# One value-block load moved to ScalarE's DMA queue, and SyncE's later loads held until a key block has landed

## What was changed

The load of part 2 (256 KB) goes from SyncE's queue to ScalarE's, behind part 1. SyncE issues x of the first sequence, then parts 0, 3 and 4, and then waits until part 4 has landed. Its other seven loads (part 5, x of the second sequence, parts 6 and 7, `w_out`, `small`, and the rest of the constants) keep their order and come behind that wait. Nothing else is changed.

```diff
             sp.dma_start(x[:, 0, :, :], a["x"][0].rearrange("(t p) d -> p t d", p=P)).then_inc(x_loaded[0], 16)
 
-            for i in (0, 2, 3, 4, 5):
+            for i in (0, 3, 4):
                 cols = W_PARTS[i][1]
                 sp.dma_start(raw[:, cols], a["w_qkv"][:, cols]).then_inc(w_loaded[i], 16)
+            sp.wait_ge(w_loaded[4], 16)
+            cols = W_PARTS[5][1]
+            sp.dma_start(raw[:, cols], a["w_qkv"][:, cols]).then_inc(w_loaded[5], 16)
             sp.dma_start(x[:, 1, :, :], a["x"][1].rearrange("(t p) d -> p t d", p=P)).then_inc(x_loaded[1], 16)
             for i in (6, 7):
                 cols = W_PARTS[i][1]
...
             act.dma_start(const[:, 0:CONST_FIRST], a["const"][:, 0:CONST_FIRST]).then_inc(const_loaded, 16)
             act.dma_start(raw[:, INNER:INNER + P], a["w_qkv"][:, INNER:INNER + P]).then_inc(w_loaded[1], 16)
+            act.dma_start(raw[:, W_PARTS[2][1]], a["w_qkv"][:, W_PARTS[2][1]]).then_inc(w_loaded[2], 16)
             yT_hi(0, 0)
             qk_hi(0)
             w_hi(2)
```

## What the kernel has to compute

```python
x = x + _layernorm(_L0_attn_ref(_layernorm(x), w_qkv, w_out, b_out))   # this step's loads are changed
x = x + _layernorm(_L0_ffn_ref(...))    # 8 experts, top 2, and a shared one
x = x + _layernorm(_L1_attn_ref(...))   # gated linear attention
x = x + _layernorm(_L1_ffn_ref(...))    # 16 experts, top 2 of 2 groups, and a shared one

def _L0_attn_ref(x, w_qkv, w_out, b_out):      # w_qkv: 128 x 3072, w_out: 1024 x 128
    q, k, v = jnp.split(x @ w_qkv, 3, axis=-1) # 16 heads of 64
    attn = softmax(einsum('bhid,bhjd->bhij', q, k) * 64 ** -0.5)
    return einsum('bhij,bhjd->bhid', attn, v) ... @ w_out + b_out
```

## The kernel as it stood

| | |
|---|---|
| Time, median of 3 | 181.81 us (181.36 to 182.47) |
| The profiled execution's own time | 181.2 us |
| Its span (slowest core) | 179.4 us; the eight cores 178.6 to 179.4 |
| PE (TensorE) busy | 166.2 us, 93% of the span |
| DVE (VectorE) busy | 157.6 us, 88% |
| ACT (ScalarE) busy | 118.0 us, 66% |
| POOL (GpSimd) busy | 103.3 us, 58% |
| DMA | 8.98 MB, mean 50 GB/s |
| Share of the chain that ended last | PE 70%, DVE 11%, ACT 5%, DMA 4% |

### Profiler output for the unedited kernel

One profiled execution on the slowest core, in us unless ns is written; L12 is line 12 of the kernel. 1 busy time (PEld: TensorE's weight loads), 2 busy tenths in 40 slices (PEclk: granted clock), 3 DMA queues, 4 the chain that ended last, 5 costly groups with the idle time before them and its releaser, 6 DMA issues.

```text
span 179.4 us, 4074 instructions; the slowest of 8 cores (178.6 to 179.4 us)
## 1 busy us (share of the span) xinstructions
PE 166.2 (93%) x1306; PEld 141.8 (79%) x1306; DVE 157.6 (88%) x492; ACT 118.0 (66%) x314; POOL 103.3 (58%) x137
## 2 busy tenths in 40 slices
PE   7789999999999999998999999999799898899980
PEld 6558868787798787797899999999557377889970
DVE  1389999989999999889669898999999969789995
ACT  2248999879958999993643464586123029999830
POOL 1227978987799756973436404760740724754761
PEclk9999999999999999999999999999999999999998
DMA  4896403034343001200000000000000000000002
GB/s 98 163 337 234 136 4 132 7 130 126 120 152 103 34 0 25 112 0 0 4 0 0 5 0 0 2 4 0 0 0 4 2 0 0 4 0 0 2 5 59
DMA packets 4165, 8.98 MB, mean 50 GB/s; under 512 B 432, under 2 KB 2096, under 8 KB 4144
## 3 DMA queue, kind: packets, MB, share of 16 engines
q1 hardware_dynamic: 3568, 8.45, 15.4%
q10 hardware_dynamic: 576, 0.26, 0.5%
HBM read 8.45 MB, written 0.26 MB: 49 GB/s over the span
## 4 chain that ended last, share of the span: by engine, by line
PE 70%; DVE 11%; ACT 5%; DMA 4%; issue 4%; POOL 2%; SPq 0%; POOLq 0%; DVEq 0%
PE bank L178 19%; PE bank L173 11%; PE bank L574 9%; PE bank L561 8%; PE bank L543 7%; PE bank L661 5%; DMA raw<-in_w_qkv 4%; PE bank L669 3%; PE bank L717 2%; ACT b_part L1091 1%; DVE stats L1556 1%; ACT L1081 1%; ACT silu L1081 1%; DVE kv L1929 1%; PE bank L647 1%
## 5 line engine op out<-in xcount | busy, mean ns | idle before, releaser
L1405 POOL TENSOR_SCALAR probs<-probs,inv_sum 128x256 f32<-128x256 f32 x60 | 31.2, 537 | 9.0 <-DVE inv_sum L1677 9.0
L173 PE MATMUL bank<-yT_hi,up_hi 128*128 128x256 f32 x108 | 31.6, 293 | 0.9 <-DVE h L1853 0.7
L1043 ACT ACTIVATE probs<-bank,neg_max 128x256 f32<-128x256 f32 x64 | 30.1, 487 | 3.2 <-DVE neg_max L1672 2.9
L178 PE MATMUL bank<-yT_lo,up_hi 128*128 128x256 f32 x108 | 30.2, 280 | 0.6 <-DVE yT_lo L1586 0.6
L178 PE MATMUL bank<-yT_hi,up_lo 128*128 128x256 f32 x108 | 30.1, 279 | 0.0
L1424 POOL TENSOR_TENSOR hw_lo<-h,hw_hi 128x512 fp32r<-128x512 f32 (+1 forms) x16 | 18.1, 1144 | 10.8 <-ACT hw_hi L1156 7.0
L173 PEld LDWEIGHTS bank<-yT_hi,up_hi 128*128 128x128 f32 x108 | 20.3, 188 | 2.2 <-DVE h L1853 0.9
L1672 DVE TENSOR_REDUCE neg_max<-bank 128x2 f32<-128x512 f32 x32 | 21.4, 676 | 0.0
L178 PEld LDWEIGHTS bank<-yT_lo,up_hi 128*128 128x128 f32 x108 | 20.3, 188 | 0.8 <-DVE yT_lo L1586 0.8
L178 PEld LDWEIGHTS bank<-yT_hi,up_lo 128*128 128x128 f32 x108 | 20.3, 188 | 0.0
L1379 POOL TENSOR_TENSOR rstd_branch<-var_eps,const 128x2 f32<-128x2 f32 x8 | 6.2, 776 | 22.7 <-DVE var_eps L1565 22.7
(11 more groups left out here) (218 smaller groups left out, 501.8 us busy)
## 6 DMA issues: line engine op xcount, KB each, us to landing
raw<-in_w SPq DMA_DIRECT2D x9, 576.0 KB, 4.0
raw<-in_w_qkv SPq DMA_DIRECT2D x4, 256.0 KB, 8.2
raw<-in_w_out SPq DMA_DIRECT2D x1, 512.0 KB, 8.5
small<-in_small SPq DMA_DIRECT2D x1, 431.0 KB, 8.6
raw<-in_w_qkv SPq DMA_DIRECT2D x2, 192.0 KB, 8.0
const<-in_const SPq DMA_DIRECT2D x1, 269.0 KB, 8.6
x<-in_x SPq DMA_DIRECT2D x2, 128.0 KB, 5.6
out<-x SPq DMA_DIRECT2D x2, 64.0 KB, 1.6
```

The lines of the kernel that those rows point to most:

```text
L173: pe.matmul(out, wh, xh, start=start, stop=False)
L178: ins = pe.matmul(out, lhs, rhs, start=False, stop=(stop and i == 1))
L1043: ins = act.activation(probs[:, u % 4, q * N:(q + 1) * N], at("score", u)[:, q * N:(q + 1) * N], ACT.Exp, bias=neg_max[:, u % 4, q:q + 1], ...
L1405: ins = pool.tensor_scalar(v, v, inv_sum[:, u % 4, q:q + 1], 1.0, ALU.mult, ALU.mult)
```

## A guess before measuring

The prediction took the string of weight splits feeding TensorE at the kernel's start as the bound. An earlier value block gains 0.4 to 0.55 us, a late query block may take back a few tenths: about 0.4 off 181.8, so 181.4 us, range 180.3 to 183.0.

## Timing with the edit

Change in run time: +1.9%.

The changed kernel takes 185.16 us (median of 6 runs, 184.35 to 185.79), the kernel before 181.78 us (181.36 to 182.47). The ratio is 1.0186, 95% interval 1.0155 to 1.0217: slower by 1.9%, or 3.4 us. The profiled execution took 184.35 us, the shortest of the six. Its slowest core is core 5, span 182.6 us at a mean granted clock of 0.989; in the five others the slowest core had 183.2 to 184.0 us. In the profile before, the slowest was core 6 with 179.4 us, and core 5 had 179.0.

What follows compares the result with a forecast made beforehand.

Steps and rivals of the forecast that it cites:

- The gain: Kernel start: value block lands before about 9.0 us, when ScalarE is free; TensorE moves up 0.4 to 0.55 us.
- the two stalls: Kernel start: TensorE's waits for VectorE's splits, 0.17 us for wq_lo and 0.23 us for wk_lo, counted as removable.
- The step that failed: Behind the hold: part 6, issued near 9 us, needs 1.9 us for 0.64 MB plus start-up, landing between 11.5 and 13.
- the backlog: Loads queued ahead of part 6 before the change: said to account for most of its 8.2 us from issue to landing.
- The way to the other side: Blocks stay at 163 GB/s, part 6 lands 1.5 to 2 us late, scores wait: 183.2 us; slower by over 1%: 0.12.
- The rest is needed later: Held loads other than the second large query block: claimed to be needed later than it; no size given.

## Review

### Why the prediction was wrong

**The main cause.** The hold keeps SyncE from issuing its seven later loads, the second batch, until 8.40 us, where the kernel before had issued the weight blocks among them (parts 5, 6 and 7) from 3 to 6 us. The second large query block (part 6) took 5.9 us from issue to landing, so it came at 15.1 us on the slowest core where ScalarE wanted it at 12.5, and TensorE idled 2.00 us. The slower clock that TensorE was then granted cost about 1.1 us more. With the hold alone the kernel took 185.24 us, as much as with the whole change (185.16); with only `w_out`, `small` and the constants held it took 182.08, and with the hold ending at 3.85 us also 182.08; the value block's move alone took 182.08 too.

**The gain was one core's, not the kernel's.** The prediction said that the value block would land before ScalarE is free, which would be worth 0.4 to 0.55 us. It landed at 7.8 to 8.4 us, and no core waited for it. The size was right for core 6, the only one that had waited: before, it took 8.61 us from ScalarE's first `yT_hi` to TensorE's scores of the second pair, the seven others 8.16 or 8.17, so the wait cost 0.44 us; with the change core 6 took 8.17 too. But the other cores had spans of up to 179.3 us against its 179.4, so in that execution the kernel had 0.1 us to gain. Of the two stalls counted into the gain, the 0.23 us for `wk_lo` was none of it: it stands on all eight cores, before and after. And what kept the block in time was the hold: on ScalarE's queue without it the block took 6.7 to 8.6 us to land where it had taken 4.8 to 7.9, and four cores waited 0.3 to 0.9 us for it; with the hold and without the move it took 5.0 to 6.0.

**The step that failed: how long a load takes once the queue is empty.** The prediction took 0.64 MB up to and with the second large query block (part 6), at 337 GB/s 1.9 us, and some start-up: landing between 11.5 and 13 us, roughly in time. Measured from issue, part 6 took 5.9 us (9.24 to 15.1), and over the eight cores ScalarE began its split between 13.8 and 15.5 us. Two things were wrong in that term. First, the rate: 167 GB/s from 9 to 15 us, not 337, which the kernel before reached after 9 us of unbroken loading. Second, the sum of bytes: in those 6 us the core moved 167 x 6 = 1.0 MB, more than the 0.64 MB up to part 6. So part of what moved belonged to loads behind it, and a load is not done when that many bytes have passed. The Trainium skill, page "DMA: Bandwidth & Descriptors", section "Why a DMA increments its semaphore by 16 and not by 1", says that a load is spread over up to 16 DMA engines that finish independently and counts as done with the last of them. The 1.0 MB against 0.64 MB agree with this; no run here shows the slowest engine by itself. Most of the 8.2 us that such a load took before was put down to the backlog, and so was expected to vanish with it. Only 2.3 us of it did. Nor had part 6 much to spare: before, it landed at 11.6 to 12.7 us, 0 to about 1 us ahead of its split, and the hold issued it 5.1 us later.

**The way to the other side was named, with too low a price.** The prediction held it possible that the blocks keep coming at 163 GB/s and that ScalarE, late with part 6, holds TensorE's scores back; it put 183.2 us on that, and gave 0.12 to all that is slower by over 1%. That is what happened, at 185.2 us. Three sizes were too low. The wait was up to 2.7 us, not 1.5 to 2. TensorE's clock fell behind the idle time: after 2.00 us of idling the slowest core ran at a mean grant of 0.62 from 17 to 21 us, and the same stretch of work lasted 8.42 us against 7.35 us on three cores that had kept the clock, 1.1 us more. The prediction had no term for it. And the time is that of the slowest of eight cores: in one execution the waits ran from 0.6 to 2.7 us and the spans from 180.2 to 182.6 us, where the kernel before had 178.6 to 179.4.

**Part 6 was not the only block at the edge.** With part 6 put first behind the hold, no core waited for it, yet the kernel took 184.76 us: VectorE now waited 2.1 us for the key block behind it (part 7) on the slowest core. On five other cores that block was only 0.2 to 0.7 us late, but its split then ran beside a split on GpSimd and took 0.96 to 1.53 us in place of 0.42. The two cores on which no block was late had spans of 179.6 and 179.8 us, where they had 179.3 and 179.4 before, with nearly as much traffic beside them. "The rest is needed later" was wrong for the key block as soon as the query block ahead of it was in time.

**What stays open.** Why the batch moves at only 167 GB/s at first. The 12 KB pitch of `w_qkv` is not the main reason: with the three blocks packed they took 6.2 us on the slowest core, part 6 took a mean of 4.9 us over the eight cores where it had taken 5.4, and the kernel took 184.81 us. Why the clock fell on some cores and not on others after the same idle time is open too. That the value block's move alone costs 0.2% goes with its later landing (four cores wait for it in place of one), but was not taken apart.

### What to carry to other kernels

A load's time from issue to landing under a backlog is not all queueing: before holding loads back, take from the trace when each held block lands and when it is first read, on every core, and subtract a landing time measured for such a batch, not bytes over the best rate. Hold only what has microseconds to spare (here `w_out`, `small` and the constants could be issued as late as 10.7 us at no cost), and expect that mending one late block uncovers the next. A wait read on one core is a gain for the kernel only if the other cores are faster by as much. On eight cores that load the same weights, price a new wait at its worst core, add what TensorE's clock may take after the idle time, and look at what the late work will then run beside.

### What the runs showed of the hardware

- Loads on ScalarE's queue did not overtake an unheld SyncE queue. The same block, issued at the same time, took 6.7 to 8.6 us to land on ScalarE's queue and 4.8 to 7.9 on SyncE's; with SyncE's later loads held back, 6.1 to 6.7 and 5.0 to 6.0.
- A fresh batch behind an idle queue was slow: 167 GB/s from 9 to 15 us with up to seven loads outstanding, where the unbroken stream of the kernel before ran at 340 GB/s from 9 to 13 us. Packing the blocks changed it little.
- TensorE's grant fell to its lower level on some cores after idle time and not on others: it fell after 2.00 us without a matmul and stayed at 1.00 after 1.66 and 1.75 us in one execution, fell on one core and stayed on another after 2.19 us in a second, and fell after gaps of 1.61 and 0.23 us in a third. The fall cost 1.0 to 1.1 us of an 8.4 us stretch.
- A 128x512 cast on VectorE took 0.42 us alone and 0.96 to 1.53 us when it was begun while GpSimd ran a 128x512 `TENSOR_TENSOR`; it ended 0.3 us after that.
